# A two-layer convolution and attention block: steps of VectorE spread, 512-byte bands, weights dealt out in pieces, and the convolved result fetched back by SP

## The diff under test

- `fetch_y` moves from ScalarE to SP, at SP's steps 8t + 10 and 8t + 13, behind the bands of that step. For the last tile it follows SP's loop. It waits for the packs whose rows lay in that tile of X (`pack_done`) and for the stores.
- The bands grow from 240 to 256 elements of 16 bits (480 to 512 bytes); a DMA of a pair then has 64 KB for 60.
- The ring of chunks for the output adds grows from 4 to 7. The first four fetches go as before; the next three wait for the end of the attention (`gd_done`, `v_done`), in whose space they lie.
- The weights of the second projection are scaled and rounded in eight pieces, behind tiles 12, 14, ... 26.
- VectorE: the last three of the seven instructions of a tile's scale go one step later (`packs_bias_out`); F_SCALE is taken into the two products with RD, and its own instruction goes; W1's high half is made in four quarters at steps 12 and 14, the low half at steps 15, 16 and 17.
- SP: W1 is loaded at step 10 for 12, the filters of the last channel tile are stored at step 13 for 15, the last rows fetched at step 23 for 20.

```diff
-BAND = (K + HALF - 1) * 2 * SROW
 COPY = 256
+BAND = COPY
-IN_RING, OUT_RING = 4, 3
+IN_RING, IN_EARLY, OUT_RING = 7, 4, 3
-SPREAD_AT, VAR_AT, SCALE_AT = MEAN_AT + 1, MEAN_AT + 2, MEAN_AT + 3
+SPREAD_AT, VAR_AT, SCALE_AT, BIAS_OUT_AT = MEAN_AT + 1, MEAN_AT + 2, MEAN_AT + 3, MEAN_AT + 4
-Y_FIRST, Y_SECOND = PPT - 2, PPT + 1
+Y_FIRST, Y_SECOND = PPT + 2, PPT + 5
-FR_STORE_AT = (1, 6, 15)
+FR_STORE_AT = (1, 6, 13)
-W1_LOAD_AT, W1_HIGH_AT, LAST_ROWS_AT = 12, 15, 20
-SECOND_AT = 12
+W1_LOAD_AT, W1_HIGH_AT, LAST_ROWS_AT = 10, 12, 23
+SECOND_AT = tuple(range(12, 12 + 4 * CT, 2))
+W1_HIGHS = {W1_HIGH_AT: (0, 1), W1_HIGH_AT + 2: (2, 3)}
+W1_LOWS = {W1_HIGH_AT + 3: (0, 1), W1_HIGH_AT + 4: (2,), W1_HIGH_AT + 5: (3,)}
...
+                def fetch_y(t, p0, p1):
+                    sp.wait_ge(pack_done, i * PACKS + (t + 1) * X_PACKS)
+                    apart(sp)
+                    stored = i * PACKS + t * PPT + p1
+                    for s in range(Y_RING):
+                        sp.wait_ge(y_out[s], (stored + Y_RING - 1 - s) // Y_RING * 16)
+                        apart(sp)
+                    for g in range(GC):
+                        sp.dma_start(x1_in_place(t, p0, p1, g), x1_stored(i, t, p0, p1, g)).then_inc(x1_landed[t], 16)
...
                         fetch_filters(ahead // PAIR)
+                    if tile_at(k, Y_FIRST) is not None:
+                        fetch_y(tile_at(k, Y_FIRST), 0, Y_HALF)
+                    if tile_at(k, Y_SECOND) is not None:
+                        fetch_y(tile_at(k, Y_SECOND), Y_HALF, PPT)
                     if k == W1_LOAD_AT:
+                        sp.wait_ge(b1_split, 1)
+                        apart(sp)
                         sp.dma_start(W1f, w1T).then_inc(w1_in, 16)
                         sp.dma_start(WR, WRT).then_inc(w1_in, 16)
...
+                fetch_y(CT - 1, 0, Y_HALF)
+                fetch_y(CT - 1, Y_HALF, PPT - 2)
+                fetch_y(CT - 1, PPT - 2, PPT)
...
                     for k in range(IN_RING):
+                        if k == IN_EARLY:
+                            sp.wait_ge(gd_done, (i + 1) * NT)
+                            apart(sp)
+                            sp.wait_ge(v_done, (i + 1) * NT)
+                            apart(sp)
                         fetch(i, k)
...
+            def second_weights(step):
+                t, high = divmod(step, 2)
+                if high:
+                    act.wait_ge(cw_high, 2 + step)
+                    act.activation(CW[:, 1, 0, t, :], CWf[:, t, :], ACT.Copy).then_inc(cw_high, 1)
+                else:
+                    act.wait_ge(c_in, 32)
+                    act.activation(CWf[:, t, :], CWf[:, t, :], ACT.Copy, scale=K_SCALE).then_inc(cw_high, 1)
...
-                    if tile_at(k, Y_FIRST) is not None:
-                        fetch_y(tile_at(k, Y_FIRST), 0, Y_HALF, range(GC))
-                    if tile_at(k, Y_SECOND) is not None:
-                        fetch_y(tile_at(k, Y_SECOND), Y_HALF, PPT, range(GC))
...
+            def packs_bias_out(t):
                 ch.after(v.scalar_tensor_tensor(out=NP[:, 1, :], in0=gmp, scalar=-1.0, in1=NP[:, 0, :],
                                                 op0=ALU.mult, op1=ALU.mult))
                 ch.after(v.tensor_tensor(NPM[:, :, :], NP[:, :, :], OWN[:, :].unsqueeze(1).to_broadcast([P, 2, PPT]), ALU.mult))
                 ch.after(v.tensor_reduce(NRM[:, :, t], NPM[:, :, :], AX.X, ALU.add))
                 v.sem_inc(norm_ready, 1)
...
                         ch.after(v.reciprocal(RD[:, :], bank[5][:, 0:KK]))
-                        ch.after(v.tensor_scalar(RD[:, :], RD[:, :], F_SCALE, None, ALU.mult))
...
                     if k == W1_HIGH_AT:
                         v.wait_ge(w1_in, (i + 1) * 32)
-                        ch.step(v.tensor_scalar(W1h, W1f, W_SCALE, None, ALU.mult))
-                    if k == W1_HIGH_AT + 1:
+                    for t in W1_HIGHS.get(k, ()):
+                        ch.step(v.tensor_scalar(W1h[:, t, :], W1f[:, t, :], W_SCALE, None, ALU.mult))
+                    for t in W1_LOWS.get(k, ()):
                         v.wait_ge(dve, ch.n)
-                        ch.after(v.scalar_tensor_tensor(out=W1l, in0=W1f, scalar=W_SCALE, in1=W1h, op0=ALU.mult, op1=ALU.subtract))
+                        ch.step(v.scalar_tensor_tensor(out=W1l[:, t, :], in0=W1f[:, t, :], scalar=W_SCALE, in1=W1h[:, t, :],
+                                                       op0=ALU.mult, op1=ALU.subtract))
```

More of the change, by code:

```diff
@@ L60 @@
 HALF = SV // 2
-BAND = (K + HALF - 1) * 2 * SROW
 COPY = 256
+BAND = COPY
+assert (K + HALF - 1) * 2 * SROW <= BAND and (1 + HALF) * 2 * SROW + BAND <= RROW
 SREC = HALF * SH * COPY
@@ L264, in conv_attention_program @@
         assert tail + 6 * CHUNK <= ARENA and NR == 4
-        X1IN = [XS[:, k * 2 * CHUNK:(k + 1) * 2 * CHUNK].bitcast(F32) for k in range(1, IN_RING)] + [
-            arena[:, tail + 4 * CHUNK:tail + 6 * CHUNK].bitcast(F32)]
+        X1IN = [XS[:, k * 2 * CHUNK:(k + 1) * 2 * CHUNK].bitcast(F32) for k in range(1, IN_EARLY)] + [
+            arena[:, at:at + 2 * CHUNK].bitcast(F32)
+            for at in [tail + 4 * CHUNK] + [2 * NT * KK + r * 2 * CHUNK for r in range(IN_RING - IN_EARLY)]]
+        assert 2 * NT * KK + (IN_RING - IN_EARLY) * 2 * CHUNK <= tail
         GD = arena[:, 0:2 * MID].bitcast(F32)
@@ L1044, in image @@
                         act.dma_start(filters_in_slot(0, 1, g, h), filters_stored(0, 1, g)).then_inc(raw_first, 16)
-                def fetch_y(t, p0, p1, groups):
-                    for s in range(Y_RING):
-                        stored = i * PACKS + t * PPT + p1
-                        act.wait_ge(y_out[s], (stored + Y_RING - 1 - s) // Y_RING * 16)
-                        apart(act)
-                    for g in groups:
-                        act.dma_start(x1_in_place(t, p0, p1, g), x1_stored(i, t, p0, p1, g)).then_inc(x1_landed[t], 16)
                 for k in range(PACKS):
@@ L1445, in image @@
                 ch.after(v.tensor_tensor(F1[:, :, :], acc[:, :, 0, :], F1[:, :, :], ALU.add))
-                v.tensor_tensor(FH[:, :, :], F1[:, :, :], RD[:, :].unsqueeze(1).to_broadcast([P, CT, KK]), ALU.mult).then_inc(f_in, 1)
-                ch.after(v.tensor_tensor(F0[:, :, :], F1[:, :, :], RD[:, :].unsqueeze(1).to_broadcast([P, CT, KK]), ALU.mult))
+                each = RD[:, :].unsqueeze(1).to_broadcast([P, CT, KK])
+                v.scalar_tensor_tensor(out=FH[:, :, :], in0=F1[:, :, :], scalar=F_SCALE, in1=each,
+                                       op0=ALU.mult, op1=ALU.mult).then_inc(f_in, 1)
+                ch.after(v.scalar_tensor_tensor(out=F0[:, :, :], in0=F1[:, :, :], scalar=F_SCALE, in1=each,
+                                                op0=ALU.mult, op1=ALU.mult))
                 v.wait_ge(f_in, i * 4 + 1)
```

55 lines of the change are left out of this document (19 added, 36 removed).

## The program it belongs to

```python
# layer 0: a convolution whose 7x7 filters are made from the image itself
key = softmax over the pixels of (K_w @ x + K_b)        # 49 rows
filters = x @ key.T                                     # 512 channels x 49
filters = conv0_w @ filters + conv0_b
filters = relu(normalized(filters) * ln_w + ln_b)
filters = conv1_w @ filters + conv1_b
out = depthwise 7x7 convolution of x with filters       # one filter for each channel
# layer 1: double attention
A = WA @ x + bA                                         # 128 x pixels
Bm = softmax over channels of (WB @ x + bB)
Vm = softmax over channels of (WV @ x + bV)
out = WR @ ((A @ Bm.T) @ Vm) + bR
# the block
x = x + layer0(gn(x));  x = x + layer1(gn(x))
```

## Baseline

| what | us |
|---|---|
| median of 2 runs | 757.32 (756.04 and 758.59) |
| the profiled execution's own time | 755.74 |
| its span on the slowest core (core 2) | 753.9 |
| spans of the 8 cores | 744.8 to 753.9 |
| TensorE matmul busy | 594.4 (79%) |
| VectorE busy | 545.6 (72%) |
| ScalarE busy | 393.1 (52%) |
| GpSimd busy | 241.6 (32%) |

### Profiler output for the unedited kernel

One profiled execution on the slowest core, in us unless ns is written; L12 is line 12 of the kernel. 1 busy time (PEld: TensorE's weight loads), 2 busy tenths in 40 slices (PEclk: granted clock), 3 DMA queues, 4 the chain that ended last, 5 costly groups with the idle time before them and its releaser, 6 DMA issues.

```text
span 753.9 us, 19351 instructions; the slowest of 8 cores (744.8 to 753.9 us)
## 1 busy us (share of the span) xinstructions
PE 594.4 (79%) x7802; PEld 494.8 (66%) x7802; DVE 545.6 (72%) x1106; ACT 393.1 (52%) x874; POOL 241.6 (32%) x238
## 2 busy tenths in 40 slices
PE   0235772999899897998777694599879989799894
PEld 0224762999899874765333693599879987476541
DVE  5987764698988945997777765377768894584396
ACT  1778770334565657866655464033445664795500
POOL 3887050000343514424775202000033452442200
PEclk9997895999999999999999696699999999999997
DMA  8855997679977550870799997799999755000048
GB/s 258 310 213 216 237 244 195 203 196 269 244 180 169 125 133 8 263 242 1 196 265 259 302 316 204 216 283 248 267 262 195 168 127 131 10 1 1 1 167 279
DMA packets 146474, 143.37 MB, mean 190 GB/s; under 512 B 41808, under 2 KB 128336, under 8 KB 141136
## 3 DMA queue, kind: packets, MB, share of 16 engines
q1 hardware_dynamic: 103888, 110.41, 50.6%
q10 hardware_dynamic: 42496, 31.71, 17.5%
HBM read 81.27 MB, written 60.82 MB: 188 GB/s over the span
## 4 chain that ended last, share of the span: by engine, by line
PE 50%; DVE 22%; DMA 10%; ACT 7%; SPq 5%; issue 4%; ACTq 1%; POOL 1%; DVEq 0%; POOLq 0%
PE bank L1825 24%; PE bank L1845 15%; DMA XS<-convolved 4%; DVE N L1635 4%; SPq L619 3%; PE bank L1745 3%; DVE TW L1516 3%; DVE N L1273 3%; DMA RAW<-filters 2%; PE bank L1765 2%; PE bank L1834 2%; DVE VB L1516 2%; DVE ST L1311 2%; DMA X<-x 1%; DVE RAW L1628 1%
## 5 line engine op out<-in xcount | busy, mean ns | idle before, releaser
L1825 PE MATMUL bank<-X,TW 128*128 128x120 f16 (+1 forms) x2016 | 125.0, 225 | 26.4 <-DVE TW L1516 23.9
L1845 PE MATMUL bank<-N 128*128 128x384 f16 x768 | 139.9, 329 | 0.0
L1825 PEld LDWEIGHTS bank<-X,TW 128*128 128x128 f16 x2016 | 121.0, 101 | 27.6 <-issue 27.5
L1825 PE MATMUL bank<-X,VB 128*128 128x120 f16 (+1 forms) x2016 | 119.6, 220 | 6.1 <-issue 3.2
L1825 PEld LDWEIGHTS bank<-X,VB 128*128 128x128 f16 x2016 | 115.5, 98 | 6.6 <-issue 6.6
L1845 PEld LDWEIGHTS bank<-N 128*128 128x128 f16 x768 | 75.8, 99 | 43.6 <-issue 1.4
L906 ACT ACTIVATE N<-X,NRM 128x512 f16<-128x512 f32 (+1 forms) x80 | 62.9, 807 | 50.0 <-DMA convolved<-N 13.6
L767 POOL TENSOR_SCALAR N<-X,NRM 128x512 f32<-128x512 f32 x32 | 31.6, 992 | 178.8 <-DMA X<-convolved 151.9
L1065 ACT ACTIVATE YS<-bank,VB 128x128 f32<-128x128 f32 x128 | 48.0, 454 | 72.3 <-PE bank L1825 63.3
L1516 DVE COPY TW<-RAW 32x1536 f16<-32x1536 f16 x88 | 55.7, 633 | 37.4 <-DMA RAW<-filters 26.6
L1065 ACT ACTIVATE N<-bank,VB 128x128 f32<-128x128 f32 x128 | 47.9, 453 | 54.1 <-PE bank L1825 35.8
(11 more groups left out here) (195 smaller groups left out, 1092.0 us busy)
## 6 DMA issues: line engine op xcount, KB each, us to landing
X<-x SPq DMA_DIRECT2D x16, 1024.0 KB, 16.5
X<-convolved ACTq DMA_DIRECT2D x56, 256.0 KB, 6.6
X<-normalized SPq DMA_DIRECT2D x6, 2016.0 KB, 20.0
RAW<-filters SPq DMA_DIRECT2D x160, 60.0 KB, 4.4
normalized<-N SPq DMA_DIRECT2D x4, 2304.0 KB, 9.5
normalized<-N SPq DMA_DIRECT2D x8, 1152.0 KB, 16.2
convolved<-YS ACTq DMA_DIRECT2D x32, 256.0 KB, 4.0
convolved<-N ACTq DMA_DIRECT2D x32, 256.0 KB, 5.0
```

What stands on the lines that cost most here:

```text
L1825: mm = pe.matmul(o, lhs, rhs, start=(n == 0 and wl == 0 and xl == 0), stop=(n == len(blocks) - 1 and wl == 1))
L1845: mm = pe.matmul(o, pixels(1, t, nt, lo), wt[:, t, :], start=(fresh and t == tiles[0] and lo == 0 and wt is W1h), stop=(last and t == tile ...
```

## A guess before measuring

TensorE was taken to bound each convolution, with full DMA engines delaying image 1 and the output adds; 1.0 + 1.2 + 3.0 + 1.6 + 3.0 + 4.0 = 13.8 us off 755.7 gave 741.9, or 743.5 at the median, range 738 to 749.

## Measured

Change in run time: -2.0%.

The changed kernel takes 740.37 us (median, 736.73 to 743.58) beside 755.28 us (752.60 to 758.59) of the kernel before on the same chips: a ratio of 0.9802, 95% interval 0.9779 to 0.9826, or 14.9 us less. That is 2% almost to the point, so whether it is "over 2%" stays open. The forecast was 743.5 us with 738 to 749 as its own range.

The account below looks back on a forecast made before the run.

Parts of the forecast that it names:

- Second weights in pieces: Softmax stage of image 0: eight pieces remove TensorE's 0.95 us gap and a smaller one; -1.0 us, bounds -1.3 to +0.5.
- F_SCALE: Softmax stage of image 0: folding away a 2.27 us instruction shortens TensorE's wait; -1.2 us, bounds -1.5 and 0.
- VectorE's steps: Image 0's convolution: spread steps let packs 17, 22, 30 start sooner; with ScalarE's release 3.0 us, bounds 1.0 and 5.
- ScalarE's release: Image 0's convolution: ScalarE no longer fetches back, 3.88 us of issue; with VectorE's steps 3.0 us, bounds 1.0 and 5.
- The tails: End of each convolution: ScalarE evicts the last pack 1.7 us earlier, half reaching the end; 0.8 us per image.
- SP fetches, image 1: Image 1's convolution: new queue order, -1.8 us up to pack 18, -1.2 for packs 22 and 30; -3.0, bounds -8 and +15.
- W1's wait: Image 1, step 12: VectorE waits 0 to 4 us for W1, landing at about 532 us; counted inside SP's fetches.
- 512 bytes: Bands of 512 for 480 bytes: bytes per ns are 17.8 and 17.5, so nothing to win; 0 us.
- rival B: Image 1, DMA queues: short packets are dear when queues are full; 6 us more gain, 737.5 us, chance 0.14.
- Ring of seven: Output adds between the images: three more fetches go out in an idle DMA stretch; -4 us, ceiling 11.4, floor 0.
- Rival C: Image 1's convolution: SP becomes the bound, +15.5 us instead of -3.0, 762 us, if pair 9 issues after 558; chance 0.08.
- Rival A: Whole kernel: most of the gain is covered, image 1's convolution stays bound by volume; 5.8 us gain, 751.5 us, chance 0.24.

Follow-up runs that it names:

- e6: The changed kernel with the second layer's weights again in two whole instructions instead of eight pieces; ratio to the kernel before 0.9771.
- e4: The changed kernel with the last three of the seven scale instructions again directly behind the first four, one step earlier; ratio to the kernel before 0.9851.
- e5: The changed kernel with W1 loaded at step 12 and its halves made in two whole instructions at steps 15 and 16; ratio to the kernel before 0.9832.
- g4: The kernel before with the convolved result fetched by SP at the changed kernel's steps and F_SCALE folded in, nothing else changed; ratio to the kernel before 0.9816.
- e1: The changed kernel with the convolved result fetched back by ScalarE again at its old steps, the last two quarters by SP; ratio to the kernel before 0.9902.
- f1: The changed kernel with tile 3's filter store at step 17 instead of 13, behind pair 9's bands; ratio to the kernel before 0.9751.
- e3: The changed kernel with bands of 240 elements, 480 bytes, again; ratio to the kernel before 0.9843.
- e2: The changed kernel with the ring of 4 instead of 7 for the chunks of the output adds; ratio to the kernel before 0.9894.

## Review

### Why the forecast came near, and which steps failed

1. *Second weights in pieces, forecast -1.0.* Failed. The mechanism was named (GpSimd closes up, the inverse root waits up to 1 us), but its size was too small: VectorE waits 2.10 us and TensorE up to 1.4 us longer than with two instructions (e6). An inverse root held up by GpSimd was also one of the prediction's own signs of being wrong. The nine kernels with eight pieces start image 0's convolution at 127.7 to 128.8 us, the four with two at 128.0 to 128.3: it is worth nothing.
2. *F_SCALE, forecast -1.2.* Right: neither the kernel after nor e6 has the gap of 1.31 us near 103 us, and the four kernels that have this step without the first start image 0's convolution 1.3 to 1.6 us earlier than before. The 0.8 of the changed kernel's own profile is the least of all; its 128.8 is the latest start of the nine.
3. *VectorE's steps, part of -3.0 with step 4.* Half failed. The scale instructions are worth 1.8 us in each image (e4), where 1.2 was forecast. W1's quarters are worth nothing in image 0 (e5): the sentence that 1.3 us leave the way of build 17 was true of that build, but the same work stands ahead of builds 15 and 16, and pack 16 is late in place of 17. The 1.4 us counted for pack 17 were not won: pack 18 of image 0 starts no sooner than before (77.8 beside 77.5 us).
4. *ScalarE's release.* The term that was sized worst. In image 0 it gives 4.1 us alone (g4), and the scale instructions on top of it 1.8 (e4), together 5.9 of the measured 6.0. The prediction had "the clock loss a little"; the clock behind the gaps was 2.2 of the 4.1 us. The shares depend on the order, though: behind pack 18 the rest of the change without the release gives 4.3 us (e1), the release alone 4.1 (g4), and both 6.3. Most of the gain at packs 22 and 30 comes with either. The prediction also put each fetch "behind a wait for its own last store" and showed an issue of 3.88 us; in the kernel before that wait is 0.4 us at most fetches, and the 3.88 is the longest issue of that core's fourteen.
   *The tails, forecast -0.8 each.* Failed: the stage from the end of a convolution gained nothing (+0.6 and -0.1).
5. *SP fetches, image 1, forecast -3.0.* Measured -5.2, by a mixture that was not the forecast one: -1.8 up to pack 18 and -1.2 behind it were forecast, +1.5 and -6.7 came. The release gives -7.0 (g4), with no loss left at packs 14, 18 and 19, smaller ones at 22 and 30, and one at pack 16 that stays. The count of bytes ahead of pair 8 was good (38 us, 39.5 measured); what it left out is behind the landing. I had pack 16 3.5 us later and pack 18 1.8 sooner. As means pack 16 is 5.3 us later and pack 18 1.5: the build took 3.66 us where 2.5 were counted behind the landing, and pack 16 ran some 2 us longer at lower clock (6.38 for 4.20; both on the slowest core). The prediction's sign for this step, pack 18 of image 1 less late by 1 to 4 us, did not come. The filter store ahead of pair 8, instead of behind pair 9, is 3.4 us of it (f1); what its move from step 15 to 13 cost isn't measured by itself.
6. *W1's wait, 0 to 4 us, counted inside step 5.* Right: 3.58 us of VectorE, of which up to 1.7 us reached a pack.
7. *512 bytes, forecast 0.* Right, in the full queues too: 39.6 ns for a mixture with 480-byte packets, 42.1 with few. One reading behind it was wrong: 850 packets with 0.36 MB are 424 bytes each, not 480, or 15.7 bytes per ns beside some 18 on the other row. That row alone could not have told; e3 does. The rule of the Trainium skill, "DMA: Bandwidth & Descriptors", section Specifications, that below 512 bytes a DMA engine does read-modify-write and does not reach its rate, is not borne out for these reads, and rival B falls with it.
8. *Ring of seven, forecast -4.0.* Right: 3.6 us of the adds (e2), up to 5.0 by the other kernels. The waits for chunks are gone, and the bound is the ring of three output buffers (6.5 us). Another 2.4 us of the adds' gain is not the ring, and has no cause shown.

Rival C fell: SP was busy from 505 to 566 us, 8.75 us for sixteen bands included, and pair 9 was issued by 549.5 us, not after 558. The time per DMA was the queue's. The same page of the Trainium skill, section "Rules for kernel authors", says that spreading DMAs over the issuing engines saves only sequencer time. The trace agrees: with these fetches on SP the core moved 261 GB/s from 505 to 545 us, no less than the 261 before, and what was won is ScalarE's time. Rival A fell with the six microseconds of image 0.

That 13.8 us stood beside 14.9 (16.6 between the two profiles) is thus in part luck, a sum of misses: 5.2 us too little for the two convolutions and 1.9 for the adds, 3.5 too much for the start and the tails, and 0.9 lost ahead of image 1 that nothing had counted.
